# Stacks copied by DMA, another softmax order, and an FFN that loads its transposed input

## The chip, the cores and the metric

The kernel runs on one core of one Trainium2 chip. The metric is the device time of one execution in microseconds; the profile records one more execution instruction by instruction.

## The reference

Three layers work on x of shape (4, 32, 32, 256): four batches of 1024 tokens with 256 channels, all float32. Cut to what matters:

```python
# 1. one-head attention with 32 features, residual
theta, phi, g = xf @ W_theta + b_theta, xf @ W_phi + b_phi, xf @ W_g + b_g
attn = softmax(einsum('bnf,bmf->bnm', theta, phi))
x = x + einsum('bnm,bmf->bnf', attn, g) @ W_out + b_out
# 2. flow attention: 8 heads of 32, all through sums over tokens
t = layernorm(x); q, k, v = split(t @ W_qkv.T); q, k = sigmoid(q), sigmoid(k)
...   # sink, source, competition and allocation per head and token
t = x + (einsum('bhnd,bhde->bhne', q, kv) * sink_incoming * sink_allocation) @ W_proj.T + b_proj
# 3. FFN whose weights are merged for each batch by a gate over 8 experts
x = layernorm(t)
g = mean_over_tokens(relu(x @ gfc1_w.T + gfc1_b) @ gfc2_w.T + gfc2_b)
W1m, W2m = W1 + einsum('be,efd->bfd', g, tv_W1), W2 + einsum('be,edf->bdf', g, tv_W2)
res = x + relu(x @ W1m.T + b1m) @ W2m.T + b2m
out = t + layernorm(res) * lng + lnb
```

## The kernel before

A batch is eight tiles of 128 tokens; a half is four tiles, 512 tokens. Each engine's program is written out by hand, with semaphores between them. A loop body works on three batches at once: the flow attention of batch b ("two" in the code), the first softmax of batch n = b + 1 ("one"), and the loads and projections of batch f = b + 2 ("ahead"). The first batch has a body of its own without "two", the third has no "ahead", the last has only "two".

**Split products.** Float32 products are made of three products in fp32r: a value is rounded into `_hi` by ScalarE and the rest put into `_lo` by VectorE. `xn_hi` and `xn_lo` hold a normalized and transposed batch so; they serve twice in a body, first for the flow attention's input (L1169 with w_qkv), then for the gate's input (L1169 with gfc1).

**Projections.** TensorE makes theta, phi and g of a half (L1179). The scores need the split product in one matmul, so `theta_stack` holds theta_hi, theta_hi and theta_lo in three groups of 32 rows, and `phi_stack` phi_lo, phi_hi and phi_hi. ScalarE writes each hi part twice (L448: g, theta, theta, phi, phi for a half), VectorE the lo parts (L710).

**Softmax.** TensorE makes the scores between the qkv matmuls (L1196), VectorE their maxima (L718). Then TensorE makes them again, transposed and with the maxima taken off (L1218), ScalarE makes the exponentials (L512), TensorE multiplies with g (L1209, one pair of tiles at a time), VectorE adds the exponentials up (L756, sums 1 to 7). Between these stand the steps of batch b: transposes of q and k (L1266, copied out by ScalarE at L455 and VectorE at L657, both with sums), head dots (L1275, copied out at L462 and L680), their transposes (L1284), the reciprocal (L810), weighted sums (L1343 to L1349).

**Batch boundary.** At the end of a body batch b is normalized (xn2, L700), transposed (L1159), split, and run through the gate (L1169, relu at L560); ScalarE's projections of batch f stand around this. Then batch n is normalized (xn1) and transposed for the next body.

**Merge.** 16 tiles of 1 MB of tv_W1 and tv_W2 pass through a ring of four buffers (L318); TensorE multiplies them with the gates (L1452), VectorE adds the base weights (L964).

**FFN.** A step is a half of a batch, eight in all. VectorE normalizes t2 into xc once more (L930), TensorE transposes it (L1461), ScalarE rounds (L570) and VectorE subtracts (L980) into `xc_hi` and `xc_lo`. For j = 0 to 7 a step makes one block of the hidden layer (L1169, six matmuls) and the second layer of the block two earlier (L1476, twelve matmuls); VectorE has the norm of the half before, in pieces (L999 to L1025). GpSimd adds biases to xc for the residual (L399). SyncE issues all large DMAs from one queue, in the order of its program.

## Time and profile before

| | before |
|---|---|
| median of 3 runs | 659.62 us (658.37 to 662.0) |
| profiled execution | 660.71 us, span 659.0 us |
| TensorE matmul busy | 591.7 us (90%) |
| VectorE busy | 437.9 us (66%) |
| ScalarE busy | 287.1 us (44%) |
| DMA traffic | 33.75 MB |

From the start to 392 us the span holds the attentions of the four batches, to 451 us the merge, to 648 us the FFN, then the last half's norm and store. A busy TensorE isn't TensorE at its peak, so the waits and the chain are read rather than the shares. The clock in the profile is the share of full speed that was granted; it has two levels, 1.2 and 2.4 GHz, so 0.50 is the lower one.

### The profile page before, as it was taken

How to read it: one execution, taken by the hardware profiler on the slowest of the kernel's cores; microseconds unless marked ns; L12 is line 12 of the kernel's file. 1: busy time of each engine (PE TensorE's matmuls, PEld its weight loads, DVE VectorE, ACT ScalarE, POOL GpSimd, SP SyncE). 2: the span in 40 equal slices, each digit the busy share in tenths (PEclk: the TensorE clock that was granted, in tenths of full speed). 3: DMA queues.
4: the chain of work that ended last, by engine and by line, in shares of the span. 5: the costliest groups of instructions: out<-in, count | busy, mean ns of one | idle time of the engine just before them, and what ended most of it. 6: DMA issues, size and time to landing. Idle time of an engine off the chain costs nothing.

```text
span 659.0 us, 10308 instructions
## 1 busy us (share of the span) xinstructions
PE 591.7 (90%) x3708; PEld 479.5 (73%) x3708; DVE 437.9 (66%) x1077; ACT 287.1 (44%) x526; POOL 109.4 (17%) x108
## 2 busy tenths in 40 slices
PE   4886989988989889897998789999999999999994
PEld 2443773867837678466775679998898988898894
DVE  2775666786657876669514746774758778777846
ACT  4255565356553574623654230002544444545441
POOL 3200500006000041000300000001713413422400
PEclk9588899998999989999999989997999999999998
DMA  6403000030000000000330037860000000000001
GB/s 187 179 2 127 1 1 1 1 128 0 0 0 0 0 1 0 1 1 0 127 133 1 0 117 259 281 237 0 1 1 33 1 32 32 0 32 32 0 33 64
DMA packets 11303, 33.75 MB, mean 51 GB/s; under 512 B 2012, under 2 KB 4735, under 8 KB 10248
## 3 DMA queue, kind: packets, MB, share of 16 engines
q1 hardware_dynamic: 10168, 33.11, 14.1%
q8 instruction: 19, 0.31, 0.2%
q10 hardware_dynamic: 1104, 0.23, 0.2%
q14 instruction: 12, 0.10, 0.0%
HBM read 29.14 MB, written 4.19 MB: 51 GB/s over the span
## 4 chain that ended last, share of the span: by engine, by line
PE 74%; DVE 11%; ACT 9%; issue 4%; DMA 1%; DVEq 0%; ACTq 0%; POOL 0%
PE ps L1169 25%; PE ps L1476 11%; PE ps L1452 9%; PE ps L1411 4%; PE ps L1159 4%; PE ps L1196 3%; PE ps L1275 2%; PE ps L1209 2%; PE ps L1218 2%; ACT phi_stack L448 2%; PE ps L1232 1%; DVE res L1017 1%; PE ps L1266 1%; DVE qk L853 1%; ACT theta_stack L448 1%
## 5 line engine op out<-in xcount | busy, mean ns | idle before, releaser
L582 ACT ACTIVATE h_hi<-ps,b_now 128x512 fp32r<-128x512 f32 x64 | 43.9, 686 | 84.8 <-PE ps L1169 84.6
L1076 DVE TENSOR_TENSOR h_lo<-h_f,h_hi 128x512 fp32r<-128x512 f32 x64 | 46.1, 721 | 51.8 <-ACT h_f L585 51.8
L1476 PE MATMUL ps<-w_hi,h_hi 128*128 128x256 f32 x256 | 72.3, 282 | 0.3 <-issue 0.3
L1476 PE MATMUL ps<-w_lo,h_hi 128*128 128x256 f32 x256 | 72.4, 283 | 0.0
L1476 PE MATMUL ps<-w_hi,h_lo 128*128 128x256 f32 x256 | 72.4, 283 | 0.0
L399 POOL TENSOR_TENSOR xb<-xc,b_now 128x256 f32<-128x256 f32 x32 | 36.1, 1156 | 167.9 <-DVE xc L930 98.7
L1452 PE MATMUL ps<-gate_pick,tv_ring 128*128 128x128 f32 x512 | 59.1, 280 | 0.9 <-DVE idle L917 0.9
L1452 PEld LDWEIGHTS ps<-gate_pick,tv_ring 128*128 128x128 f32 x512 | 58.9, 196 | 0.9 <-DVE idle L917 0.9
L1169 PE MATMUL ps<-xc_hi,w_hi 128*128 128x512 f32 x128 | 53.1, 415 | 2.4 <-DVE xc_lo L980 2.3
L718 DVE TENSOR_REDUCE neg_halves<-ps 128x1 f32<-128x512 f32 x64 | 40.0, 683 | 21.0 <-PE ps L1196 21.0
L1476 PEld LDWEIGHTS ps<-w_hi,h_hi 128*128 128x128 f32 x256 | 48.8, 191 | 3.5 <-issue 0.7
L1169 PE MATMUL ps<-xc_lo,w_hi 128*128 128x512 f32 x128 | 51.2, 400 | 0.0
L1169 PE MATMUL ps<-xc_hi,w_lo 128*128 128x512 f32 x128 | 50.6, 396 | 0.0
L1476 PEld LDWEIGHTS ps<-w_lo,h_hi 128*128 128x128 f32 x256 | 48.8, 191 | 2.5
L1476 PEld LDWEIGHTS ps<-w_hi,h_lo 128*128 128x128 f32 x256 | 48.8, 191 | 0.0
L390 POOL TENSOR_TENSOR idle_pool<-eps_ln 128x1 f32<-128x1 f32 x4 | 1.1, 264 | 286.4 <-ACT val L560 286.4
L964 DVE TENSOR_TENSOR w_merged<-ps,w_t 128x512 f32 x32 | 35.5, 1123 | 18.6 <-PE ps L1452 18.6
L1169 PE MATMUL ps<-w_qkv_hi,xn_hi 128*128 128x256 f32 (+1 forms) x128 | 44.9, 350 | 0.3 <-DVE xn_lo L644 0.3
L585 ACT ACTIVATE h_f<-ps,b_now 128x512 f32<-128x512 f32 x64 | 43.6, 681 | 0.0
L1169 PE MATMUL ps<-w_qkv_lo,xn_hi 128*128 128x256 f32 (+1 forms) x128 | 43.3, 339 | 0.0
L1169 PE MATMUL ps<-w_qkv_hi,xn_lo 128*128 128x256 f32 (+1 forms) x128 | 43.2, 338 | 0.0
L570 ACT ACTIVATE xc_hi<-ps 128x512 fp32r<-128x512 f32 x16 | 9.4, 596 | 62.2 <-PE ps L1461 62.2
(217 smaller groups left out, 1284.9 us busy)
## 6 DMA issues: line engine op xcount, KB each, us to landing
tv_ring<-in_L_ffn_tv_W_dram SPq DMA_DIRECT2D x16, 1024.0 KB, 5.0
xin<-in_x_dram SPq DMA_DIRECT2D x4, 1024.0 KB, 5.0
t<-in_x_dram SPq DMA_DIRECT2D x4, 1024.0 KB, 7.0
out_dram<-res SPq DMA_DIRECT2D x7, 512.0 KB, 2.7
w_rows<-in_L_ffn_W_dram SPq DMA_DIRECT2D x2, 1024.0 KB
stage<-in_L_attn_W_qkv_dram SPq DMA_DIRECT2D x1, 768.0 KB
out_dram<-xc SPq DMA_DIRECT2D x2, 256.0 KB, 2.3
stage<-in_L_attn_W_proj_dram SPq DMA_DIRECT2D x1, 256.0 KB
```

Of the source, the lines that this page charges most:

```text
L399: nc.gpsimd.tensor_tensor(xb[:, half * HT + i, :], xc[:, i, :], b2_now[:, half, :], ALU.add)
L448: ins = nc.scalar.activation(dst[to, half], ps[rows, i, :], ACT.Identity, bias=bias_tpg[rows, 0:1])
L582: nc.scalar.activation(h_hi[:, j, :], ps[:, j % 2, :], ACT.Relu, bias=b1_now[:, half, j:j + 1])
L585: nc.scalar.activation(h_f32[:, j % 2, :], ps[:, j % 2, :], ACT.Relu, bias=b1_now[:, half, j:j + 1]).then_inc(h_act, 1)
L718: nc.vector.tensor_reduce(neg_halves[:, u // 2, u % 2:u % 2 + 1], ps[:, u % 3, :], AX.X, ALU.max, negate=True).then_inc(max_done, 1)
L964: nc.vector.tensor_tensor(dst, src, base.unsqueeze(2).broadcast_to([P, 4, B, 32]), ALU.add).then_inc(bank_free, 1)
L1076: nc.vector.tensor_tensor(h_lo[:, j, :], h_f32[:, j % 2, :], h_hi[:, j, :].bitcast(F32), ALU.subtract).then_inc(h_split, 1)
L1159: last = tr(ps[:, banks[n], i * P:(i + 1) * P], src[:, half * HT + i, c * P:(c + 1) * P], ident[:])
L1169: last = mm(dst, w, m, start=(i == 0), stop=(i == len(terms) - 1))
L1411: last = mm(ps[:, 4 + t % 4, 0:C], q_t[:, c, t * P:(t + 1) * P], kv_proj[:, c, :], start=(c == 0), stop=(c == CC - 1))
L1452: last = mm(ps[:, 2 * k + g, i * P:(i + 1) * P], rows, gate_pick[:, s].rearrange("p b r -> p (b r)"), start=(s == 0), stop=(s == 1))
L1476: last = mm(ps[:, 4 + 2 * half + i // 2, (i % 2) * C:(i % 2 + 1) * C], hs[:, j, tok], ws[:, j, :], start=(j == 0 and k == 0 and i % 2 == 0 ...
```

## The change

Four things change.

1. ScalarE writes theta_hi and phi_hi once. Two DMAs on SyncE's queue copy them to the other 32 rows when both halves are written; TensorE waits for them ahead of a batch's first score.
2. Softmax order: one copy of transposed q and k goes from ScalarE to VectorE (`T_ACT` 6 to 5); on VectorE the copy of the dots stands ahead of sum 1, and the sums come later; on TensorE the products with g come after odd blocks instead of even ones.
3. At each batch boundary xn_hi and xn_lo of the gate's input are stored to a DRAM buffer, a half at a time. They may be written again when these stores have landed (kept_hi, kept_lo).
4. The FFN's xc_hi and xc_lo are loaded from that buffer. The transposes, roundings and subtractions of xc (L1461, L570, L980) are gone; VectorE still makes xc for GpSimd's residual.

```diff
+    normal_t = nc.dram_tensor("normal_t", [B, 2, 2, P, CC, HALF], F32).ap()
...
+            def copy_stacks(n):
+                sp.wait_ge(stack_hi, 4 * n + 4)
+                for stack, rows, copy in ((theta_stack, THETA_ROWS, PHI_ROWS), (phi_stack, PHI_ROWS, G_ROWS)):
+                    sp.dma_start(stack[copy, :].bitcast(F32), stack[rows, :].bitcast(F32)).then_inc(stack_copied, 16)
+
+            def keep_normalized(b):
+                for half in range(2):
+                    cols = slice(half * HALF, (half + 1) * HALF)
+                    sp.wait_ge(xn2_hi, 4 * b + 2 * half + 2)
+                    sp.dma_start(normal_t[b, half, 0], xn_hi[:, :, cols].bitcast(F32)).then_inc(kept_hi[half], 16)
+                    sp.wait_ge(xn2_lo, 4 * b + 2 * half + 2)
+                    sp.dma_start(normal_t[b, half, 1], xn_lo[:, :, cols].bitcast(F32)).then_inc(kept_lo[half], 16)
+
+            def load_normalized(b, half):
+                cols = slice(half * HALF, (half + 1) * HALF)
+                sp.dma_start(xc_hi[:, :, cols].bitcast(F32), normal_t[b, half, 0]).then_inc(xc_loaded[half], 16)
+                sp.dma_start(xc_lo[:, :, cols].bitcast(F32), normal_t[b, half, 1]).then_inc(xc_loaded[half], 16)
+
+            copy_stacks(0)
             for b in range(B):
...
+                if b == 2:
+                    copy_stacks(1)
                 sp.dma_start(t2[:, b], x_tok[b]).then_inc(t_loaded, 16)
...
+            for b in range(B - 1):
+                keep_normalized(b)
+                if b < B - 2:
+                    copy_stacks(b + 2)
...
             for n in range(2 * FJ):
                 if n == EARLY:
+                    keep_normalized(B - 1)
...
+                if n == FJ:
+                    for half in range(2):
+                        sp.wait_ge(kept_hi[half], 16 * B + 16)
+                        sp.wait_ge(kept_lo[half], 16 * B + 16)
+                    load_normalized(0, 0)
+                if n == FJ + 4:
+                    load_normalized(0, 1)
                 src = tv1[n] if n < FJ else tv2[n - FJ]
...
-            with sp.Fori(0, B - 1) as b:
-                store(b, 0, res[:])
-                store(b, 1, res[:])
-            store(B - 1, 0, res[:])
+            for b in range(B):
+                for half in range(2):
+                    if b < B - 1:
+                        sp.wait_ge(h_ready, (2 * b + half + 1) * FJ)
+                        load_normalized(b + 1, half)
+                    if (b, half) != (B - 1, 1):
+                        store(b, half, res[:])
...
-                for k in pieces:
-                    rows, to, dst = ((G_ROWS, G_ROWS, g_t), (THETA_ROWS, THETA_ROWS, theta_stack),
-                                     (THETA_ROWS, PHI_ROWS, theta_stack), (PHI_ROWS, PHI_ROWS, phi_stack),
-                                     (PHI_ROWS, G_ROWS, phi_stack))[k]
+                for rows, dst in ((G_ROWS, g_t), (THETA_ROWS, theta_stack), (PHI_ROWS, phi_stack)):
...
-                    if not last and j in (5, 6):
-                        round_xc(nb, nh, j - 5)
...
-                        if j in (5, 6):
-                            residue_xc(nb, nh, j - 5)
...
                 if u == 0:
                     pe.wait_ge(stack_lo, n * 4 + 4)
+                    pe.wait_ge(stack_copied, n * 32 + 32)
...
-                    if m >= 2 and m % 2 == 0:
+                    if m >= 3 and m % 2:
                         weighted_values(m // 2 - 1)
...
-                        pe.wait_ge(xc_lo_done, b * 4 + half * 2 + 2)
+                        pe.wait_ge(xc_loaded[half], b * 32 + 32)
...
-                    if not last and j in (4, 5):
-                        transposes_xc(nb, nh, j - 4)
```

ScalarE at a batch boundary, in the loop's body, before (L448 is a projection's copy, L437 the rounding of the transposed xn, L560 the gate's relu, L431 the square root for the next norm):

```order
L448 ACTIVATE g_t<-ps,bias_tpg 32x512
L448 ACTIVATE theta_stack<-ps,bias_tpg 32x512 x2
L437 ACTIVATE xn_hi<-ps 128x512 x4
L448 ACTIVATE phi_stack<-ps,bias_tpg 32x512 x2
L443 REGISTER_ALU
L448 ACTIVATE g_t<-ps,bias_tpg 32x512
L448 ACTIVATE theta_stack<-ps,bias_tpg 32x512 x2
L448 ACTIVATE phi_stack<-ps,bias_tpg 32x512 x2
L560 ACTIVATE val,gate_halves<-ps,gfc_bias 128x512 x2
L431 ACTIVATE std<-mean_var,eps_ln 128x8
```

The same place now (L489, L481, L599 and L473 are these lines there):

```order
L489 ACTIVATE g_t<-ps,bias_tpg 32x512
L489 ACTIVATE theta_stack<-ps,bias_tpg 32x512
L489 ACTIVATE phi_stack<-ps,bias_tpg 32x512
L481 ACTIVATE xn_hi<-ps 128x512 x4
L487 REGISTER_ALU
L489 ACTIVATE g_t<-ps,bias_tpg 32x512
L489 ACTIVATE theta_stack<-ps,bias_tpg 32x512
L489 ACTIVATE phi_stack<-ps,bias_tpg 32x512
L599 ACTIVATE val,gate_halves<-ps,gfc_bias 128x512 x2
L473 ACTIVATE std<-mean_var,eps_ln 128x8
```

Behind the rounding of xn stand three copies instead of seven; the first half's phi has moved ahead of it.

TensorE in the softmax block of the loop's body, before, from the head dots (L1275) to the weighted columns and the second products with g (L1209 is the product with g, L1218 two scores of a block, L1284 the dots' transposes, L1343 the weighted sums):

```order
L1275 MATMUL ps<-qk_t,partner 32x512 x8
L1218 MATMUL ps<-theta_stack,phi_stack 128x512 x2
L1284 MATMUL ps<-ident,dots_t 128x128 x8
L1209 MATMUL ps<-numer,g_tok 32x512 x4
L1218 MATMUL ps<-theta_stack,phi_stack 128x512 x2
L1343 MATMUL ps<-qk,sink_source 32x512 x8
L1218 MATMUL ps<-theta_stack,phi_stack 128x512 x2
L1349 MATMUL ps<-ones,weighted 128x2 x4
L1209 MATMUL ps<-q_t,g_tok 32x512 x4
```

The same stretch now (L1300, L1243, L1309, L1368, L1234, L1374 for these lines):

```order
L1300 MATMUL ps<-qk_t,partner 32x512 x8
L1243 MATMUL ps<-theta_stack,phi_stack 128x512 x2
L1309 MATMUL ps<-ident,dots_t 128x128 x8
L1243 MATMUL ps<-theta_stack,phi_stack 128x512 x2
L1368 MATMUL ps<-qk,sink_source 32x512 x8
L1234 MATMUL ps<-numer,g_tok 32x512 x4
L1243 MATMUL ps<-theta_stack,phi_stack 128x512 x2
L1374 MATMUL ps<-ones,weighted 128x2 x4
L1243 MATMUL ps<-theta_stack,phi_stack 128x512 x2
```

Each product with g has moved behind the next two scores; at the block's end the last two products stand together.

VectorE in the same block, before (L756 is a running sum of the exponentials, L680 the copy of the dots, L810 the reciprocal):

```order
L657 TENSOR_SCALAR qk_t,half_sums<-ps 128x512 x2
L664 SCALAR_TENSOR_TENSOR sums<-half_sums 128x4
L667 TENSOR_TENSOR partner<-sums,blockdiag 128x4x4
L756 TENSOR_TENSOR x_t<-numer 128x1024
L680 TENSOR_SCALAR dots_t<-ps 128x512
L756 TENSOR_TENSOR x_t<-q_t,x_t 128x1024
L810 RECIPROCAL sink_source<-ps 128x8x16
```

And now (L691, L698, L701, L790, L714, L842):

```order
L691 TENSOR_SCALAR qk_t,half_sums<-ps 128x512 x3
L698 SCALAR_TENSOR_TENSOR sums<-half_sums 128x4
L701 TENSOR_TENSOR partner<-sums,blockdiag 128x4x4
L714 TENSOR_SCALAR dots_t<-ps 128x512
L790 TENSOR_TENSOR x_t<-numer 128x1024
L842 RECIPROCAL sink_source<-ps 128x8x16
```

VectorE has three copies of transposed q and k instead of two ahead of the partner sums, and the dots' copy stands ahead of the first sum.

## Rows read from the trace of the kernel before

**Rows 1.** The chain of waits, shares of the span by engine

```profile
PE 74%; DVE 11%; ACT 9%; issue 4%; DMA 1%; DVEq 0%; ACTq 0%; POOL 0%
```

**Rows 2.** The chain in order, in an FFN step: start us, us, what

```profile
494.61 1.39 PE ps L1169 x6
496.00 1.43 PE ps L1476 x12
497.43 0.44 PE ps L1461 x4
...
503.34 0.61 DVE xc_lo L980
```

**Rows 3.** First and last of six FFN steps: length, engines (count), PEclk, DMA, GB/s

```profile
480.10:504.17 24.07, 23.41 (x153) 21.15 (x152) 16.97 (x48) 11.29 (x19) 8.36 (x8) 1.00 0.00 1
...
600.62:624.41 23.79, 23.70 (x153) 21.43 (x153) 18.90 (x50) 11.29 (x19) 7.89 (x8) 1.00 0.06 22
```

**Rows 4.** Timelines of PE and ACT at a boundary with projections: start, us, engine, line

```profile
230.35 0.50 PE L1169 MATMUL ps<-xn_hi,gfc_hi 128*128 128x512 f32 x1 [0.91 <-DVE xn_lo L644]
232.26 1.39 ACT L448 ACTIVATE theta_stack<-ps,bias_tpg 32x512 fp32r<-32x512 f32 x2
238.53 3.32 PE L1159 MATMUL ps<-ident,xn 128*128 128x128 f32 x16 [2.29 <-DVE xn L700]
242.59 0.50 PE L1169 MATMUL ps<-w_qkv_hi,xn_hi 128*128 128x512 f32 x1
```

**Rows 5.** Timelines of PE and DVE at the boundary without projections

```profile
314.10 0.51 PE L1169 MATMUL ps<-xn_hi,gfc_hi 128*128 128x512 f32 x1
315.28 1.27 DVE L644 TENSOR_TENSOR xn_lo<-ps,xn_hi 128x512 fp32r<-128x512 f32 x2
319.98 1.07 PE L1159 MATMUL ps<-ident,xn 128*128 128x128 f32 x8
321.32 2.53 DVE L644 TENSOR_TENSOR xn_lo<-ps,xn_hi 128x512 fp32r<-128x512 f32 x4 [0.20 <-ACT xn_hi L437]
322.66 0.50 PE L1169 MATMUL ps<-w_qkv_hi,xn_hi 128*128 128x512 f32 x1 [0.33 <-DVE xn_lo L644]
```

**Rows 6.** Window in the transposes of rows 4 (PEclk third from the end)

```profile
239.00:240.00 1.00, 1.00 (x7) 0.95 (x6) 0.72 (x4) 0.60 (x1) 0.25 (x2) 0.50 0.00 0
```

**Rows 7.** Timelines of ACT and PE in the softmax block of the second body

```profile
181.43 0.69 ACT L455 ACTIVATE qk_t<-ps,eps_flow 128x512 f32<-128x512 f32 x1
184.17 0.50 PE L1218 MATMUL ps<-theta_stack,phi_stack 112*128 112x512 f32 x1 [1.67 <-ACT numer L512]
187.50 1.09 PE L1284 MATMUL ps<-ident,dots_t 128*128 128x128 f32 x8 [0.31 <-DVE dots_t L680]
201.17 1.06 PE L1209 MATMUL ps<-q_t,g_tok 128*32 128x512 f32 x8 [1.02 <-ACT q_t L512]
```

**Rows 8.** The chain in order, at the start and ahead of the first body

```profile
18.31 0.69 ACT phi_stack L448
20.10 9.47 PE ps L1196 x16
67.47 3.67 PE ps L1159 x16
```

**Rows 9.** DMA issues: engine, count, KB each, median us to landing

```profile
tv_ring<-in_L_ffn_tv_W_dram SPq DMA_DIRECT2D x16, 1024.0 KB, 5.0
out_dram<-res SPq DMA_DIRECT2D x7, 512.0 KB, 2.7
w_out_all<-in_L_conv_W_out_dram SPq DMA_DIRECT2D x4, 32.0 KB, 2.5
b_out_all<-in_L_conv_b_out_dram SPq DMA_DIRECT2D x1, 128.0 KB, 4.7
```

**Rows 10.** Merge: the page's group, then a window of the stage

```profile
L1452 PE MATMUL ps<-gate_pick,tv_ring 128*128 128x128 f32 x512 | 59.1, 280 | 0.9 <-DVE idle L917 0.9
435.00:440.00 5.00, 5.00 (x47) 5.00 (x47) 3.31 (x4) 0.00 (x0) 0.00 (x0) 1.00 0.88 312
```

More of the change, by code:

```diff
@@ L197, in hybrid_kernel @@
             sem, ["x_loaded", "t_loaded", "weights_loaded", "small_loaded", "w_loaded", "stored"])
+        kept_hi, kept_lo, xc_loaded = [[sem(f"{name}{half}") for half in range(2)]
+                                       for name in ("kept_hi", "kept_lo", "xc_loaded")]
         tv_loaded = [sem(f"tv_loaded{i}") for i in range(RING)]
@@ L263, in hybrid_kernel @@
         TOK_BANKS = (6, 4)
-        T_ACT = 6
+        T_ACT = 5
         LAG = 2
@@ L431, in layer_std, with round_transposed @@
                 nc.scalar.activation(dst[:], src[:, :, 1], ACT.Sqrt, bias=eps_ln[:, 0:1]).then_inc(done, 1)
-            def round_transposed(dst, ready, done, first, b):
+            def round_transposed(dst, ready, done, first, b, free=None):
                 for n in range(4):
                     half, c = n // 2, n % 2
+                    if free is not None and c == 0:
+                        act.wait_ge(free[half], b * 16 + 16)
                     act.wait_ge(ready, b * 4 + n + 1)
@@ L487, in act_batches @@
                 if two:
-                    round_transposed(xn_hi, xn1_t_ready, xn1_hi, 4, b)
+                    round_transposed(xn_hi, xn1_t_ready, xn1_hi, 4, b, free=kept_hi)
                 if not two:
@@ L501, in act_batches @@
                 if two:
-                    for g in range(2):
-                        transposed_qk(b, 1, g)
+                    transposed_qk(b, 1, 0)
                 if not two:
@@ L618, in _ @@
             nc.vector.memset(idle[:, 0:1], 0.0).then_inc(gh_done, 4)
+            for half in range(2):
+                nc.vector.memset(idle[:, 1 + half:2 + half], 0.0).then_inc(kept_hi[half], 16)
+                nc.vector.memset(idle[:, 3 + half:4 + half], 0.0).then_inc(kept_lo[half], 16)
             nc.vector.memset(sink_source[:], 0.0).then_inc(consts_made, 1)
@@ L637, in step2, with residues @@
                 step(dve_step2, ins)
-            def residues(hi, lo, hi_done, lo_done, first, b, pieces=range(4)):
+            def residues(hi, lo, hi_done, lo_done, first, b, pieces=range(4), free=None):
                 for n in pieces:
                     half, c = n // 2, n % 2
+                    if free is not None and c == 0:
+                        dve.wait_ge(free[half], b * 16 + 16)
                     cols = slice(half * HALF, (half + 1) * HALF)
@@ L787, in dve_batches @@
                 if two:
-                    residues(xn_hi, xn_lo, xn1_hi, xn1_lo, 4, b)
+                    residues(xn_hi, xn_lo, xn1_hi, xn1_lo, 4, b, free=kept_lo)
                 if one:
@@ L800, in dve_batches @@
                 if two:
-                    for g in range(2, CHUNKS):
+                    for g in range(1, CHUNKS):
                         transposed_qk(b, g)
                     partner_sums(b)
+                    transposed_dots(b, 0)
                     if one:
                         sum_numerators(n, [1])
-                    transposed_dots(b, 0)
-                    if one:
-                        sum_numerators(n, [2])
                     dve.wait_ge(dots_tok, b * 2 + 1)
@@ L949, in _ @@
             normalized_input(0, 0)
+            for half in range(2):
+                dve.wait_ge(kept_hi[half], 16 * B + 16)
+                dve.wait_ge(kept_lo[half], 16 * B + 16)
             for second in range(2):
@@ L1454, in _ @@
                             last.then_inc(merge_ready, 1)
-            def transposes_xc(b, half, c):
-                if c == 0:
-                    pe.wait_ge(xc_ready, b * 2 + half + 1)
-                for i in range(HT):
-                    last = tr(ps[:, 2 + c, i * P:(i + 1) * P], xc[:, i, c * P:(c + 1) * P], ident[:])
-                last.then_inc(xc_t_ready, 1)
             def ffn_output(b, half, j, tiles=range(HT)):
```

43 lines of the change are left out of this document (14 added, 29 removed).

## The prediction

> **What bounds the kernel now.** First the chain of waits, then the same chain in order of time, then the timeline of each engine where the chain leaves TensorE. By the chain TensorE holds 74% of the span, VectorE 11%, ScalarE 9% [rows 1]: TensorE is the bound, and whatever takes work off it, or ends a wait of it, is worth its length. Four places are touched.
>
> In the FFN the chain is a beat of 1.39 us (six first-layer matmuls) and 1.43 us (twelve second-layer ones), broken twice in a step by 0.44 us of transposes of xc, and at the step's end by a wait: VectorE's split of the last transposed piece (xc_lo, L980), late behind the scaling of res [rows 2]. A step without both would be 8 x (1.39 + 1.43) = 22.56 us; six of them take 624.41 - 480.10 = 144.31 us [rows 3].
>
> Between two batches TensorE ends the gate's matmuls, stands 2.29 us for the next batch's xn, and transposes it in 3.32 us; ScalarE has until then been writing projections twice over [rows 4]. The next batch boundary has no projection in it, and there the transposes follow the gate matmuls at once [rows 5].
>
> In the softmax block of a batch TensorE waits 1.67 us for the first exponential, 0.31 us for dots_t and 1.02 us for the last exponential [rows 7]; the other blocks repeat these waits (three blocks in all).
>
> At the start, scores begin 1.1 us after ScalarE's last projection copy, and TensorE's xn transposes of the first batch at 67.47 likewise wait for projection copies [rows 8].
>
> **The change, part by part.** Durations are from the profiled execution: 660.71 us for a span of 659.0; the median of the runs is 659.62, so 1.1 us comes off at the end.
>
> *FFN.* Gone from TensorE: 8 pairs of four transposes at 0.44 us [rows 2]; from ScalarE 16 copies, from VectorE 16 subtractions. For six steps the sum is 144.31 - 6 x 22.56 = 8.95 us, which counts transposes and boundary waits together. The pair ahead of the loop and the pair in the first step add 4 x 0.44 = 1.76 us. Total 10.7 us. What is late next: h_lo of the last hidden block. It has both second-layer and first-layer work of the following step ahead of its use (about 5.6 us of beat), and VectorE was busy only 18.90 us of a 23.79 us step [rows 3] and loses two subtractions of some 0.6 us; so I take no new wait. Were the boundary wait to remain and only the transposes to go, the sum would be 16 x 0.44 = 7.0 us.
>
> The new wait there is xc_loaded. Behind it on TensorE is everything. SyncE issues a half's load when the first layer is done with that half, but stands before it at the store of an earlier half; that store's data is ready about one step later. The load then has most of a 22 us step to land, against 5.0 us for a 1 MB load and 2.7 us for a 0.5 MB store [rows 9]. Nothing to pay.
>
> *Projections.* Two of five ScalarE copies per half go, four per batch at 0.69 + 0.01 us [rows 4]: 2.8 us. In the first batch this makes the last copy end at 16.2 instead of 19.0. But scores now also wait for the two SBUF-to-SBUF DMAs. No such DMA is in the trace; the rows that bound it are 2.5 us (32 KB) and 4.7 us (128 KB, queued behind a 1 MB load) [rows 9]. The queue is empty then, so the former: with the two issued one after the other scores start near 19.1, a gain of 1.0 us (between +1.4 and -0.8). For the second batch qkv work covers the DMAs, and 67.47 comes 2.8 us earlier. SyncE's load of t for the first batch is now behind these copies, which nobody feels: it is read only after the first softmax.
>
> *Batch boundary.* With three copies instead of seven behind the split of xn, ScalarE is free when the gate's first matmuls end, and the boundary becomes the later one's: from the gate's first matmul to the next qkv 322.66 - 314.10 = 8.56 us [rows 5] instead of 242.59 - 230.35 = 12.24 us [rows 4]. That is 3.7 us at each of two boundaries, 7.4 us; some 1.2 us of each is the clock: the sixteen transposes after the 2.29 us gap took 3.32 us at a granted 0.50 (the lower level, 1.2 GHz) [rows 6], the later boundary's eight took 1.07 us. If the gap goes and the clock falls all the same, 2 x 2.5 = 5.0 us are left. The Trainium skill (TensorE: Matmul & The Clock Gate, Part 1) has the low clock as the default state that activity releases; by it the clock should stay up once the gap is gone, and 7.4 stands; a clock that stays low is the case of 5.0.
>
> The new wait is that xn_hi and xn_lo may be overwritten only after their store to DRAM. The tightest is VectorE's third xn_lo: the last store can be issued when the split ends at 315.28 + 1.27 = 316.55, and the buffer is rewritten at about 321.32 + 1.27 = 322.6 [rows 5], 6.0 us later. A 0.5 MB store takes 2.7 us [rows 9], so there is room for two in a row. Behind a late one: VectorE's stack residues, and TensorE's qkv. If all four stores ran one after another from there, 10.8 us, each of three boundaries would lose 4.8 us. I take nothing. The Trainium skill (DMA: Bandwidth & Descriptors, Anatomy of one DMA) warns that completion waits for the write's receipt, longest when the target is HBM, some 2 us plus bytes over 436 GB/s; that makes 3.2 us for such a store, an estimate, and it speaks against the change where several queue up. The 2.7 us of the stores here has that receipt in it.
>
> *Softmax block.* One qk_t copy (0.69 us) moves from ScalarE to VectorE, which was idle there, so the first wait of 1.67 falls to 1.0. dots_t goes ahead of a running sum, and 0.31 is gone. The products with g come one block later each, so the last two stand together while the last exponentials are made: 1.02 falls to about 0.2. Per block 3.00 - 1.2 = 1.8 us, three blocks 5.4 us. Bounds: all three waits gone, 3.0 per block; or VectorE's extra 0.69 us lands in front of the partner sums and nothing else helps, -0.7.
>
> *Merge of the weights.* Two pairs of 0.5 MB loads are put into the ring's queue. TensorE takes 59.1 us for 16 tiles, 3.7 us each, and a tile's load is issued three tiles ahead, 11.1 us; it lands in 5.0 us [rows 9, 10]. One more MB in front costs about 3 us at the stage's 312 GB/s: 8 of 11 us. DMA engines are at 0.88 there, so the cover is thin the second time. I take nothing; without cover 2 x 3.4 us.
>
> Sum: 10.7 + 1.0 + 2.8 + 7.4 + 5.4 = 27.3 us. 660.7 - 27.3 = 633.4 for the profiled one, 632.3 as median.
>
> **Rivals.**
> *The attention part gives less.* The clock stays low (2.4 us less), the softmax order gains only the 0.67 us of the moved copy (3.4 less): about 638. For it: these terms are chains of short waits, where the next one is often close behind. Against: the later boundary shows the very order that is to come.
> *Transfers get in the way.* Stores late by up to 4.8 us at three boundaries, or ring tiles late by 3.4 us twice: 637 to 650. For it: 16 MB of new traffic through DRAM. Against: at the boundaries the DMA engines have nothing else to do.
> *Slower than before: the stores to DRAM become the bound.* At each of three boundaries VectorE and ScalarE stand for the store. The gain is eaten when each loses 27.3 / 3 = 9.1 us, that is when the last store lands 15.1 us after 316.55 instead of 6.0; a batch's 2 MB would then have moved at under 140 GB/s. At 100 GB/s it would be about 6 us more per boundary: 677. Against it: 0.5 MB in 2.7 us, receipt included, and 312 GB/s in the merge.
> *It does not do what it says:* the loads are late because SyncE stands at a store's wait. The FFN would then show an xc_loaded wait at each step; to lose its 10.7 us it would have to be 1.5 us at each of seven, and the load would have to take some 18 us. About 643.
>
> **How the numbers follow.** Forecast (626 to 637): 0.74. Attention part gives less (636 to 642): 0.13. Transfers in the way (637 to 650): 0.07. Loads late in the FFN: 0.03. Slower: 0.03. The range 626 to 642 leaves out the worse half of the transfers, the late loads, the slower case and a little at the low end where all three softmax waits vanish (3.6 us more) or the clock rises earlier in other places. Half a percent, 3.3 us, is about what can be told from no change here: faster 0.95, same 0.02, slower 0.03.
>
> **What would show it.** FFN steps of about 22.6 us without an idle TensorE row at the boundary; if a wait on a DMA named xc_hi or xc_lo stands there, that step is wrong. Boundaries of 8.6 us from the gate's first matmul to qkv, with the xn transposes at clock 1.00. In the softmax block about 1.2 us of idle TensorE. First scores near 19.1; after 20.1 the copies cost more than they save. Merge of 59 us as before; more says that the ring was late. The forecast is wrong if VectorE or ScalarE waits on normal_t for more than a microsecond, or if the span falls by less than 18 us.

## The result, and the profile after

The changed kernel takes 630.86 us, the median of four runs; a run of 837.74 us, at a mean granted clock of 0.645, was in a slow state and is left out of the ratio, and the other three lie between 628.15 and 631.42 us with a median of 630.30. The kernel before took 659.0 us beside it. The ratio is 0.956, 95% interval 0.950 to 0.962. The forecast was 632.3 us, its range 626 to 642. The profiled execution has a span of 629.5 us, 29.5 less than that of before.

The page of the changed kernel: busy time, then the chain's shares, to be read against [rows 1].

```profile
PE 576.3 (92%) x3644; PEld 471.4 (75%) x3644; DVE 434.2 (69%) x1073; ACT 264.9 (42%) x486; POOL 110.6 (18%) x108
...
PE 76%; DVE 9%; ACT 4%; issue 2%; DVEq 0%; POOL 0%; ACTq 0%
```

TensorE is still the bound, and its share has grown: what went was its transposes and its waits for ScalarE and VectorE.

The FFN after, as windows (length; busy time of PE, PEld, DVE, ACT, POOL; PEclk, DMA share, GB/s): the first and the last of six steps, then all six. They answer [rows 3].

```profile
459.79:482.35 22.56, 22.56 (x146) 20.52 (x145) 15.86 (x43) 10.31 (x17) 8.33 (x8) 1.00 0.13 46
572.59:595.15 22.56, 22.56 (x146) 20.52 (x145) 19.00 (x51) 10.31 (x17) 8.35 (x8) 1.00 0.20 70
459.79:595.15 135.36, 135.36 (x866) 123.11 (x865) 107.72 (x285) 61.88 (x102) 50.01 (x48) 1.00 0.20 66
```

Each step is 22.56 us, and TensorE is busy in all of it: 135.36 of 135.36 us. Neither the wait on VectorE of [rows 2] nor a wait on the loads is left.

The batch boundary that [rows 4] show, in PE's timeline after (start, us, engine and line, tiles, idle before it and what ended it):

```profile
215.21 0.50 PE L1193 MATMUL ps<-xn_hi,gfc_hi 128*128 128x512 f32 x1 [0.91 <-DVE xn_lo L678]
...
221.09 1.06 PE L1183 MATMUL ps<-ident,xn 128*128 128x128 f32 x8
222.38 1.07 PE L1183 MATMUL ps<-ident,xn 128*128 128x128 f32 x8 [0.23 <-DVE xn L734]
223.38 0.68 PE L1210 MATMUL ps<-ident,g_t 32*128 32x32 f32 x8
223.99 0.51 PE L1193 MATMUL ps<-w_qkv_hi,xn_hi 128*128 128x512 f32 x1
```

From the gate's first product to qkv it is 8.78 us instead of 12.24. The 2.29 us gap is 0.23, and sixteen transposes take 2.13 us instead of 3.32.

Windows of the same boundary, while the stores to DRAM run (columns as above):

```profile
215.00:218.00 3.00, 2.79 (x12) 2.29 (x13) 3.00 (x15) 2.81 (x5) 0.00 (x0) 1.00 1.00 369
218.00:221.00 3.00, 3.00 (x14) 2.15 (x12) 1.88 (x10) 1.74 (x5) 0.00 (x0) 1.00 1.05 369
221.00:222.00 1.00, 1.00 (x9) 0.86 (x8) 1.00 (x4) 0.87 (x3) 0.01 (x1) 1.00 0.64 131
```

The DMA engines are full until a little before 222 at 369 GB/s (the two stack copies stand behind the four stores), PE's clock stays at 1.00, and no instruction waits for a store.

Where the time went, at marks on TensorE: how many us sooner than before the same work starts (the kernel before at 0). "FFN" has the new FFN alone, "stacks" the stack copies alone, "softmax" the softmax order alone; a second profiled execution of the changed kernel stands beside the first. "End of merge" is the first of the small bias products behind it; where the old FFN is kept, eight transposes of xc, 0.96 us, still stand ahead of that mark.

| start of | FFN | stacks | softmax | changed | changed again |
|---|---|---|---|---|---|
| first scores | -0.1 | 0.8 | 0.3 | 1.0 | 0.9 |
| first xn transposes | 1.3 | 3.7 | 3.0 | 7.6 | 7.5 |
| batch 0 qkv | 1.1 | 4.0 | 2.8 | 8.3 | 8.2 |
| batch 0 output projection | -0.9 | 4.0 | 3.4 | 9.1 | 8.9 |
| batch 1 qkv | -0.8 | 7.4 | 4.5 | 12.5 | 12.4 |
| batch 1 output projection | -0.8 | 7.4 | 7.1 | 15.1 | 15.0 |
| batch 2 qkv | -0.7 | 10.9 | 8.3 | 18.6 | 18.5 |
| batch 2 output projection | -0.7 | 10.9 | 10.8 | 21.0 | 20.9 |
| batch 3 qkv | -0.8 | 10.9 | 9.7 | 21.0 | 20.8 |
| merge | -2.4 | 8.8 | 8.6 | 18.6 | 18.4 |
| end of merge | 0.1 | 8.0 | 8.6 | 18.7 | 18.6 |
| end | 10.4 | 7.8 | 8.8 | 29.5 | 29.4 |

### The profile page after: what moved, and what is told of

Same layout as the page of the kernel before. It is cut to its first block, busy times and chain, and to the rows that moved or that the text cites. A ratio compares the mean times of both kernels' runs of the same rounds, so it can differ in the third digit from the quotient of the medians.

```text
span 629.5 us, 10158 instructions
## 1 busy us (share of the span) xinstructions
PE 576.3 (92%) x3644; PEld 471.4 (75%) x3644; DVE 434.2 (69%) x1073; ACT 264.9 (42%) x486; POOL 110.6 (18%) x108
## 4 chain that ended last, share of the span: by engine, by line
PE 76%; DVE 9%; ACT 4%; issue 2%; DVEq 0%; POOL 0%; ACTq 0%
PE ps L1193 29%; PE ps L1494 14%; PE ps L1477 10%; PE ps L1436 4%; PE ps L1300 2%; PE ps L1183 2%; PE ps L1234 2%; PE ps L1221 2%; PE ps L1243 2%; PE ps L1411 1%; DVE q_t L734 1%; PE ps L1291 1%; PE ps L1368 1%; PE ps L1309 1%; DVE xn L734 1%
## 5 line engine op out<-in xcount | busy, mean ns | idle before, releaser
L1105 DVE TENSOR_TENSOR h_lo<-h_f,h_hi 128x512 fp32r<-128x512 f32 x64 | 47.8, 747 | 46.3 <-ACT h_f L619 46.2
L1477 PE MATMUL ps<-gate_pick,tv_ring 128*128 128x128 f32 x512 | 59.8, 282 | 0.9 <-DVE idle L949 0.9
L537 ACT ACTIVATE qk<-ps 128x512 f32<-128x512 f32 x32 | 19.2, 599 | 31.9 <-PE ps L1193 31.9
```

Of the source, the lines that this page charges most:

```text
L537: nc.scalar.activation(qk[:, t, :], ps[:, 4 + 2 * t % 3, :], ACT.Sigmoid).then_inc(qkv_done, 1)
L1105: nc.vector.tensor_tensor(h_lo[:, j, :], h_f32[:, j % 2, :], h_hi[:, j, :].bitcast(F32), ALU.subtract).then_inc(h_split, 1)
L1477: last = mm(ps[:, 2 * k + g, i * P:(i + 1) * P], rows, gate_pick[:, s].rearrange("p b r -> p (b r)"), start=(s == 0), stop=(s == 1))
```

## Experiments

My theory was that the three parts of the change add up, each by the waits it takes away. The rivals were that a part is worth much more or less than its term because of the clock, and that the stores were close to being a new wait.

**The FFN part alone.** The stack copies on ScalarE and the old softmax order, with these lines kept:

```diff
+ sp.dma_start(normal_t[b, half, 0], xn_hi[:, :, cols]...).then_inc(kept_hi[half], 16)
+ sp.dma_start(xc_hi[:, :, cols]..., normal_t[b, half, 0]).then_inc(xc_loaded[half], 16)
- transposes_xc(nb, nh, j - 4); round_xc(...); residue_xc(...)
```

> The kernel before with the FFN part alone: the normalized input is stored by four DMAs per batch and loaded back, the stacks and the softmax order stay as before. My theory: six steps lose the DVE wait and the transposes and come to 22.56 us each, the first transposes go, so 9 to 11 us are gained (median near 649) and the 12 stores cost nothing, since each lands before its buffer is rewritten. Rival 1 (the loads or stores get in the way): under 5 us gained, with waits on the loads ahead of a step or on the stores at a batch boundary. Rival 2 (the FFN gain is larger because the whole kernel after it shifts): over 14 us.

Measured: 649.17 us beside 658.67 (ratio 0.986, 0.982 to 0.989). By the table everything ahead of the merge is where it was to 2.4 us, and 10.3 us come from the end of the merge on, 11.2 with the transposes that stood ahead of that mark. The theory holds; of the rivals neither shows.

**The stack copies alone.**

```diff
- for k in pieces:  (five copies, two of them to theta_stack and phi_stack a second time)
+ for rows, dst in ((G_ROWS, g_t), (THETA_ROWS, theta_stack), (PHI_ROWS, phi_stack)):
+ sp.dma_start(stack[copy, :]..., stack[rows, :]...).then_inc(stack_copied, 16)
```

> The kernel before with the stack copies alone made by DMA instead of ScalarE; no stores, no loads, softmax order as before. My theory: 1.0 us at the start, 2.8 us at the first batch's projection copies, 3.5 us at each of two batch boundaries: about 10.8 us gained (median near 648). Whether the first batch gains 3.8 in all, or 7.6 as the trace of the changed kernel shows, tells whether the other 3.8 us there belong to the change or to the granted clock: I expect 3.8 at a full clock in 47 to 56 us. Rival 1: the boundaries gain only half, since the next wait (VectorE's residues) ends almost as late: under 7 us in all. Rival 2: the DMA copies land late at the boundaries (a wait on them ahead of the scores): under 7 us, with that wait in the trace.

Measured: 651.03 us (646.77 to 652.89; ratio 0.987, 0.982 to 0.992). The table gives 0.8 us at the start, 2.9 to the first xn transposes, 3.5 at each boundary: 10.9 us by the third batch, as forecast; then 2.9 are lost between batch 3's qkv and the end of the merge, where the clock stands at 0.50 from 384 to 388 and at 0.66 to 0.76 in three windows ahead of it. The first batch gains 3.7 and not 7.6, so the other 3.9 of the changed kernel are not these copies' work. But the clock there was not at 1.00 as I had expected: the output projection took 3.68 us as before.

**The softmax order alone.**

```diff
- T_ACT = 6
+ T_ACT = 5
- if m >= 2 and m % 2 == 0:
+ if m >= 3 and m % 2:
      weighted_values(m // 2 - 1)
  partner_sums(b)
- sum_numerators(n, [1])
  transposed_dots(b, 0)
+ sum_numerators(n, [1])
```

> The kernel before with the softmax order alone (one transposed copy from ScalarE to VectorE, the numerator sums and the weighted values later). My prediction's term was 1.8 us a block, 5.4 in all; the trace of the changed kernel shows 2.5 a block. My theory now: the block gains 2.5 us each, 7.5 in all (median near 652), since PE's waits ahead of its weight loads go along with the waits that stand in PE's rows. Rival 1: only the waits in PE's rows count, 5.4 us. Rival 2: a part of the 2.5 belongs to the stores or the stacks, and this kernel gains under 4 us.

Measured: 649.32 us (ratio 0.986, 0.982 to 0.990). Batches 1 and 2 gain 2.57 and 2.46 us from qkv to the output projection, where 1.8 were predicted. Batch 0 gains only 0.55, since its first qkv products ran at a low clock. And 2.7 us come in the first batch ahead of its xn transposes, where no instruction was taken out.

Another 1.2 us come at each of the two boundaries with projections, which this kernel leaves as they were. TensorE still waits for the next xn there, but its transposes run at full clock: sixteen in 2.1 us instead of the 3.32 of [rows 4]. The timeline of PE and a window:

```profile
231.40 1.06 PE L1156 MATMUL ps<-ident,xn 128*128 128x128 f32 x8 [2.27 <-DVE xn L699]
...
231.00:234.00 3.00, 2.37 (x21) 2.03 (x22) 2.85 (x8) 1.73 (x4) 1.99 (x4) 1.00 0.00 0
```

So the three parts do not simply add up. A boundary gains 3.4 to 3.5 us by the stacks alone, 1.2 by the softmax order alone and 3.46 by both, as each of them takes back the same 1.2 us of clock; the first batch gains 2.9 and 2.7 us by them up to its xn transposes, and 6.6 in the changed kernel. At the end the parts make 27.0 us, the changed kernel 29.5.

What is in the 2.5 us: windows from qkv of batch 1 to its output projection, 267 or 268 matmuls at clock 1.00 in each. In order: the kernel before, the softmax order without the moved copy (an experiment below), the changed kernel.

```profile
157.21:203.19 45.98, 42.55 (x267) 28.33 (x265) 29.00 (x44) 25.11 (x49) 6.53 (x2) 1.00 0.00 0
```

```profile
150.55:194.62 44.07, 41.51 (x268) 28.65 (x266) 29.34 (x45) 25.35 (x50) 7.69 (x2) 1.00 0.00 0
```

```profile
144.67:188.05 43.38, 41.49 (x267) 28.66 (x265) 29.97 (x47) 24.68 (x48) 7.81 (x2) 1.00 0.00 0
```

Length less PE's busy time is what PE waited: 3.43, 2.56 and 1.89 us. The waits fell by 1.54 us, near the 1.8 predicted; another 1.06 is busy time of the same matmuls, 42.55 to 41.49, which a sum of waits leaves out. It comes with the order of the products and not with the moved copy, whose 0.67 us are all wait. Most of it doesn't need fewer waits either: batch 0 of the kernel that has only the values later (an experiment below) waits more, 4.84 us, and has 41.81 us of busy time, where the kernel before has 42.54 and 3.43:

```profile
68.24:114.89 46.65, 41.81 (x268) 28.60 (x266) 28.92 (x44) 25.08 (x49) 4.08 (x1) 1.00 0.00 1
```

The profile models where a matmul ends, so the split between wait and busy time is rough; why the order shortens the busy time is not shown.

**The changed kernel again.** No edit.

> The changed kernel once more, for a second profiled execution. My theory: the median is 628 to 633 us, and the stretches that stood at the lower granted clock (340 to 344, 360 to 364, 373 to 377 and 437 to 443 us) stand elsewhere or at another length, so the 3.7 us that the first batch gained beyond the prediction and the 3.1 us that the last batch and the merge lost are the clock's and vary by 1 to 4 us a stretch. Rival: the low stretches stand in the same places with the same length to 0.3 us, and so belong to the kernel's order of work.

Measured: 630.13 us (627.42 to 631.59; ratio 0.956, 0.952 to 0.960). For the two profiled executions the rival was right. By the table they agree to 0.2 us at every mark, and their low stretches are the same ones. In windows, first 340:344, 360:364, 373:377 and 437:443 of the first execution, then the same of the second:

```profile
340.00:344.00 4.00, 4.00 (x22) 3.83 (x22) 3.86 (x13) 0.00 (x0) 0.00 (x0) 0.59 0.00 0
360.00:364.00 4.00, 3.80 (x20) 3.28 (x18) 3.48 (x10) 2.28 (x4) 0.00 (x0) 0.65 0.32 116
373.00:377.00 4.00, 3.73 (x17) 3.73 (x18) 1.23 (x4) 0.00 (x0) 0.00 (x0) 0.50 0.97 398
437.00:443.00 6.00, 6.00 (x15) 4.69 (x15) 2.31 (x5) 2.84 (x6) 4.00 (x6) 0.50 0.01 3
```

```profile
340.00:344.00 4.00, 4.00 (x23) 3.83 (x22) 3.86 (x12) 0.00 (x0) 0.00 (x0) 0.61 0.00 0
360.00:364.00 4.00, 3.80 (x19) 3.37 (x20) 3.47 (x10) 2.28 (x4) 0.00 (x0) 0.67 0.27 99
373.00:377.00 4.00, 3.55 (x16) 3.56 (x17) 1.41 (x6) 0.00 (x0) 0.00 (x0) 0.50 1.02 416
437.00:443.00 6.00, 6.00 (x15) 4.51 (x15) 2.13 (x5) 2.67 (x6) 3.82 (x5) 0.50 0.01 3
```

Both have a mean clock of 0.958 (631.42 and 631.59 us). The five other executions that compare were only timed, and have 0.962 or 0.963 and 627.42 to 630.65 us; so it is not shown that every execution has all of these stretches.

**The transposes put back, as work that nobody waits for.**

```diff
+ def dead_transposes(b, half, c):
+     for i in range(HT):
+         tr(ps[:, 2 + c, i * P:(i + 1) * P], ident[:], ident[:])
+ if not last and j in (4, 5):
+     dead_transposes(nb, nh, j - 4)
```

> The changed kernel, with the 64 transposes on PE put back into the FFN part as work whose result nobody reads (a constant is transposed into two free banks, no wait, no copy): eight at j = 4 and 5 of seven steps, eight ahead of the loop. It tells how much of the FFN's 10.3 us is PE's own work and how much the wait on VectorE and the new place of the work. My theory: each pair costs its PE time of 0.87 us, a step goes from 22.56 to 23.43 us, and the FFN loses 7.0 us (median near 637.5); the other 3.3 us are the DVE wait of 0.61 a step that stays away. Rival 1: the transposes fill waits of PE and cost nothing (under 2 us), the gain was the wait on the split. Rival 2: they push PE out of step with VectorE and a new wait appears, over 9 us.

Measured: 638.55 us (ratio 0.969, 0.965 to 0.973), span 637.3. A step in the window view:

```profile
461.17:484.60 23.43, 23.43 (x154) 21.37 (x153) 15.27 (x42) 10.29 (x18) 8.31 (x8) 1.00 0.14 45
```

23.43 us, busy throughout, as forecast. From the first output product to the end the kernel loses 6.3 us for seven pairs. So of the 10.1 us that the FFN part alone gains in that stretch 6.3 are PE's own work; the rest, 3.8 us, is the wait on VectorE and what hung on it.

**Each store made twice.**

```diff
  sp.dma_start(normal_t[b, half, 0], xn_hi[:, :, cols]...).then_inc(kept_hi[half], 16)
+ sp.dma_start(normal_u[b, half, 0], xn_hi[:, :, cols]...).then_inc(kept_hi[half], 16)
- act.wait_ge(free[half], b * 16 + 16)
+ act.wait_ge(free[half], b * 32 + 16)
```

> The changed kernel with each store of the normalized input made twice (the second into another buffer in DRAM), so that 4 MB instead of 2 MB leave at each boundary and the split waits for both. My theory: the stores had 2.3 us to spare at the boundaries with projections, twice the bytes take 5.7 us more at the 364 to 378 GB/s seen, so VectorE and then PE wait about 3.4 us at each of the two boundaries and 2 to 5 us at the third, with the releaser DMA in the rows of the split: 7 to 12 us slower (median near 640). Rival 1: the stores have far more to spare than that and nothing changes (within 1.5 us). Rival 2: a store's bytes leave its source early and the wait is shorter than the traffic says: 2 to 5 us.

Measured: 641.23 us (ratio 0.973, 0.970 to 0.977), 11.1 more than the changed kernel's 630.13. VectorE's timeline at the three boundaries:

```profile
150.34 1.29 DVE L681 TENSOR_TENSOR xn_lo<-ps,xn_hi 128x512 fp32r<-128x512 f32 x2 [3.21 <-DMA normal_u<-xn_lo]
...
233.09 1.29 DVE L681 TENSOR_TENSOR xn_lo<-ps,xn_hi 128x512 fp32r<-128x512 f32 x2 [2.84 <-DMA normal_u<-xn_lo]
...
314.99 1.29 DVE L681 TENSOR_TENSOR xn_lo<-ps,xn_hi 128x512 fp32r<-128x512 f32 x2 [4.03 <-DMA normal_u<-xn_lo]
```

Waits of 3.2, 2.8 and 4.0 us. In the changed kernel the last single store of the second boundary is issued at 217.70 and lands 3.5 us later, and the split of the third and fourth piece starts near 223.8: 2.6 us to spare, 2.1 at the other two boundaries, which twice the bytes use up. The mechanism of the slower rival is real; its price is not reached with the bytes stored once.

**One copy moved from ScalarE to VectorE, nothing else.**

```diff
- T_ACT = 6; for g in range(2): transposed_qk(b, 1, g)         (ScalarE)
+ T_ACT = 5; transposed_qk(b, 1, 0)                            (ScalarE)
+ for g in range(1, CHUNKS): transposed_qk(b, g)               (VectorE)
```

> The kernel before with one of the six transposed copies of a batch taken from ScalarE to VectorE, and nothing else of the softmax order. The whole order gave 2.5 us a block. My theory: the copy alone takes 0.67 us off ScalarE ahead of the numerators and so 0.67 us off the 1.67 us wait, about 0.7 us a block; the other 1.8 us come from the values and sums being later. Rival: the copy alone is all of it, 2 us or more a block. A sum of this and the next run far from 2.5 means that the two need one another.

Measured: 658.92 us beside 659.4 (ratio 0.999, 0.997 to 1.002): no gain that could be told. In batch 1 the first wait fell from 1.67 to 0.99 us and the block by 0.67, as the theory says. Where the clock fell instead it went again: batch 2 began its qkv at 0.50 (window 242:246) and lost 1.0 us, batch 0 lost 1.4 in the same way (0.50 in 71:75).

**The weighted values one step later, nothing else.**

```diff
- if m >= 2 and m % 2 == 0:
+ if m >= 3 and m % 2:
      weighted_values(m // 2 - 1)
```

> The kernel before with the weighted values alone one step later on PE (after the odd score blocks instead of the even ones), the copies and the sums as they were. My theory: the wait of 1.02 us on the last numerator and part of the switches between kinds of work go, about 1 to 1.8 us a block. Rival 1: nothing, since PE then only waits at another place (under 0.3 us a block). Rival 2: slower, since the numerators' four slots come free later and ScalarE waits for them (the block 0.5 us longer or more).

Measured: 664.47 us beside 659.4 (ratio 1.010, 1.007 to 1.013): slower. PE's waits in batch 1, from qkv to the output projection:

```profile
PE ps L1218 <- ACT numer L512: 1.7, 1, 1.7
PE ps L1343 <- DVE sink_source L810: 1.5, 1, 1.5
PE ps L1275 <- DVE partner L674: 1.1, 1, 1.1
PE ps L1284 <- DVE dots_t L680: 0.3, 1, 0.3
PE ps L1218 <- ACT q_t L512: 0.3, 1, 0.3
```

The wait for the last exponential fell from 1.02 to 0.3, but PE now reaches the products with sink_source and partner sooner, and on VectorE these stand behind running sums that wait for exponentials: 1.5 and 1.1 us, where before there were 0.28 and none. After the first of these PE's clock was at 0.57 (window 187:191). I had looked for the cost in the numerators' slots; it was VectorE's order.

**Values and sums later, no copy moved.**

```diff
- if m >= 2 and m % 2 == 0:
+ if m >= 3 and m % 2:
  partner_sums(b)
- sum_numerators(n, [1])
  transposed_dots(b, 0)
- sum_numerators(n, [2])
+ sum_numerators(n, [1])
```

> The kernel before with the values one step later on PE and the numerator sums one step later on VectorE, but no copy taken from ScalarE. The copy alone gave 0.7 us in one block and nothing in the whole; the values alone made the two blocks 2.3 and 3.8 us longer, since PE then waited for VectorE's sink_source and partner, which stood behind a sum that waits for a numerator. My theory: the two orders belong together, so this kernel gains 1.8 us in each of the blocks of the second and third batch (2.5 less the copy's 0.67). Rival 1: without the copy ScalarE stays late and the gain is under 0.5 us a block. Rival 2: all of the 2.5 us come from the orders.

Measured: 649.12 us beside 659.79 (ratio 0.984, 0.980 to 0.988). The blocks of batches 1 and 2 gain 1.91 and 1.82 us, the one of batch 0 1.89. The theory holds: the two orders give 1.9 together, the copy 0.7 on top of them (44.07 and 43.38 us in the windows above), and the later values need the later sums. Whether the sums alone would gain was not run. Yet as a whole it is as fast as the full softmax order (649.32): that one lost in batch 0 at a low clock what the copy gave.

**The small bias products ahead of the merge.**

```diff
+ for j in range(FJ): mm(ps[:, 7, ...], hidden_chunk(b1_rows[:], j), gates[:], ...)
+ for b in range(B): mm(ps[:, 5 + b // 2, ...], gates_wide[:, b, :], b2_rows[:], ...)
  pe.wait_ge(small_done, 1)
  (merge)
- (the same 24 products)
```

> The changed kernel with the 24 small bias products moved from between the merge and the FFN to ahead of the merge, where PE waits 0.87 us for VectorE anyway. In the changed kernel they take 4.1 us after the merge and the first six products of 128x512 run at a granted clock of 0.50 (18 of them 7.0 us instead of 4.2). My theory: the clock fell because of these small products, so the FFN starts at full clock: from the merge's end to the first output product 4.3 instead of 11.1 us, and 3 to 4 us more ahead of the merge, so 3 to 4 us gained in all (median near 627). Rival 1: the clock falls at the same place without them, 1 us gained or less. Rival 2: the low clock moves with them into the merge and costs there what it saves here: within 1 us.

Measured: 632.29 us (627.76 to 632.68; ratio 0.957, 0.954 to 0.960): no faster than the changed kernel. The timeline and two windows of PE:

```profile
374.33 3.76 PE L1469 MATMUL ps<-b_rows,gates_wide 9*128 9x256 f32 x8
...
374.00:378.00 4.00, 4.00 (x11) 2.80 (x10) 0.33 (x2) 0.00 (x0) 0.00 (x0) 0.50 0.87 355
438.00:443.00 5.00, 4.45 (x18) 3.23 (x18) 2.39 (x10) 2.53 (x4) 4.14 (x6) 1.00 0.01 3
```

The FFN does start at full clock, its first output product 5.1 us after its first product instead of 7.0, and 6.7 us after the merge's end instead of 11.0. But ahead of the merge the clock is low, as it was there without them, and the products pay for it: the eight larger ones take 3.76 us instead of 2.33, and the gate's first product to the merge 14.0 us instead of 10.7. From the gate to the FFN's first output 2.0 us are won, less than expected. The first batch lost more than that, in code that is the same as in the changed kernel: its first projection took 4.75 us instead of 3.65, and its later one ran partly at a low clock.

**The first batch's copies on VectorE, with the biases ahead.**

```diff
- copy_stacks(0)
+ nc.vector.tensor_copy(stack[copy, half], stack[rows, half]...).then_inc(stack_copied, 8)
```

> The kernel of the run before this one (biases ahead of the merge), and the first batch's four stack copies made by VectorE instead of two DMAs. In the changed kernel PE waits 2.46 us there for the copy of phi_stack; four copies of 32x512 on VectorE beside its four residues end about 1.1 us sooner. My theory: the first scores start at 17.9 instead of 19.0 us, 1.1 us gained beside the run before, unless the granted clock, which stands at 0.50 there, shifts. Rival: VectorE's copies delay its residues and its copy of g, and the scores start no sooner (within 0.3 us).

Measured: 630.2 us (629.1 to 633.81; ratio 0.955, 0.952 to 0.958). In the timelines of the changed kernel and of this one, the first scores:

```profile
19.03 9.52 PE L1221 MATMUL ps<-phi_stack,theta_stack 96*128 96x512 f32 x16 [2.46 <-DMA phi_stack<-phi_stack]
```

```profile
18.27 4.14 PE L1223 MATMUL ps<-phi_stack,theta_stack 96*128 96x512 f32 x7 [1.61 <-DVE phi_stack L748]
```

0.76 us sooner, of 1.1 expected; gone again by the first xn transposes (61.10 against 59.86), since the transposes of xin and the projection ahead of them took 7.5 us instead of 5.8 (clock 0.61 in 50:53). Neither version beats the changed kernel.

**The kernel before again.** No edit.

> The kernel before once more, for a second profiled execution. The two executions of the changed kernel agreed to 0.2 us at every mark, also in the stretches of low clock. My theory: the same holds here up to the merge, with the low stretch at 47 to 56 us in its place (0.62, 0.81 and 0.76), so that the 2.9 us which the first batch gained beyond the sum belong to the order of the work. Rival: the stretch is missing or shorter by 1 us or more, and the 2.9 us were this execution's.

Measured: a span of 659.0 us, the same, and every mark within 0.15 us. The first batch's low stretch (47:50, 50:53, 53:56), in this execution:

```profile
47.00:50.00 3.00, 2.24 (x12) 2.12 (x14) 0.82 (x1) 0.60 (x1) 0.00 (x0) 0.65 0.01 3
50.00:53.00 3.00, 3.00 (x23) 2.32 (x19) 0.00 (x0) 0.00 (x0) 0.00 (x0) 0.78 0.00 0
53.00:56.00 3.00, 3.00 (x20) 2.63 (x21) 2.54 (x10) 1.85 (x4) 0.00 (x0) 0.79 0.00 0
```

It is in its place. All kernels with the values one step later (the softmax order, values alone, values and sums, and everything built on the changed kernel) take 2.00 us for the 16 products of the first output projection; all with the old order (before, twice; FFN alone; stacks alone; the copy alone) take 3.58 to 3.68. One edit, the values alone, switches it. The transposes of xin and the projection behind them do not follow that order: they take 5.8 us at full clock with the old order too (FFN alone, the copy alone), and 7.5 us with the new one in the two kernels that have the biases ahead.

## Why the prediction came out as it did

The time missed by 1.4 us, 2.0 against the median of three, with terms that missed by more and cancelled; that it came so close is partly luck.

| step | predicted | changed kernel |
|---|---|---|
| FFN, from the merge's last product | 10.7 | 11.6 |
| start, first scores | 1.0 | 1.0 |
| first batch's projection copies | 2.8 | 6.6 |
| two batch boundaries | 7.4 | 6.9 |
| three softmax blocks | 5.4 | 5.8 |
| merge | 0 | -0.7 |
| last batch, up to the merge | 0 | -2.4 |
| first xn transposes to qkv | 0 | 0.7 |
| sum | 27.3 | 29.5 |

*FFN*: right in kind and near in size; 22.56 us a step, no wait in its place. From the first output product to the end 10.2 us are gained, where the working had 9.8; the first transposes were worth 0.96 instead of 0.88; the remaining 0.5 us lie between them, where part of the work runs at a low clock. The loads land in 4.7 and 5.5 us, the ring's tiles in 7.2 instead of the 5.0 of [rows 9], still ahead of their use: the merge takes 59.8 us instead of 59.1 [rows 10], but no instruction waits for a tile, and the loss is the clock's. The FFN part alone puts the same loads into the ring's queue and takes 57.4 us at full clock. Windows of the merge, the changed kernel and the FFN part alone:

```profile
373.27:433.08 59.81, 59.80 (x513) 59.69 (x513) 40.41 (x50) 0.00 (x0) 0.00 (x0) 0.96 0.74 271
```

```profile
394.31:451.75 57.44, 57.44 (x513) 57.32 (x513) 40.51 (x50) 0.00 (x0) 0.00 (x0) 1.00 0.78 285
```

*First batch*: the term was right for what it named (2.9 us with the stacks alone) and left out 3.8 us more. Of these, 3.4 us lie in the output projection, the transposes of xin and the projection (7.8 against 11.2 us) and are their clock. The later values raised it in the output projection (1.7 us); what raised it in the other two (1.7 us) is open, as they don't follow that order in the other kernels. The working took rows at a low clock as they stood and never asked whether an edit ahead of them would change it.

*Boundaries*: the same move as on paper, 3.46 us each instead of 3.7. The missed piece is the 0.68 us of g transposes, which the boundary without projections in [rows 5] does not have; a wait of 0.33 us for xn_lo stands there instead. Taking one boundary's length for another's needs their instructions compared. The clock stayed at 1.00 once the gap had gone. That agrees with the Trainium skill (TensorE: Matmul & The Clock Gate, Part 1), by which the low clock is the default and activity releases it. But the gap by itself doesn't bring the clock down, as the working took it: with the softmax order alone, and with values and sums, the gap of 2.3 us is still there and the transposes behind it run at 1.00. Which of the two kept the clock up in the changed kernel, the closed gap or the order ahead of it, is not separated; each alone gives the 1.2 us.

*Softmax block*: the step was mis-sized, 1.8 us for 2.5. The first wait fell to 1.0 us, the one for dots_t went and the last fell to 0.3, much as the working had them; the wait for sink_source grew from 0.28 to 0.59, which it had not, so in all the waits fell by 1.5 us. The working had no term for the 1.1 us of busy time that went with the new order. The sum looks close (5.4 and 5.8) only because the first qkv products of batch 0 ran at a clock of 0.60 and 0.54 and took 1.8 us back there. The working credited the copy, the dots and the values with a wait each; the runs show that they do not come apart like that: the values alone cost time, the copy alone gives 0.7 in its block.

*Last batch*: 2.4 us are lost from batch 3's qkv to the merge, in code that the change leaves alone but for four stores. From the products of qk and val to the gate it takes 23.3 us instead of 22.5, from there to the merge 10.7 instead of 9.4, with the low stretches 340:344, 360:364 and 373:377 above. The kernels of the experiments lie between 22.1 and 23.9 in the first of these and between 9.4 and 10.7 in the second (the two with the biases there aside), with no relation to the part that they change; the kernel with the biases ahead, which has the changed kernel's program up to the gate, takes 22.5 in the first. The prediction had no term for this.

*Stores*: costed at nothing, rightly, but with less to spare than the working said. The rewrite is some 6 us behind the last split, as counted; the last store, though, lands behind the three ahead of it, 3.9, 3.5 and 4.0 us after its issue at the three boundaries instead of the 2.7 of [rows 9]. An estimate by the Trainium skill (DMA: Bandwidth & Descriptors, Anatomy of one DMA) was 3.2 us for one store alone; that section has its figures from DMAs that GpSimd issues, and these are SyncE's. The first store of a row agrees with it at two boundaries (3.1 us; 3.7 at the other). The last of four in a queue takes longer, and it decides. The range of that rival (4.8 us a boundary if all four ran one after another) is about what the doubled stores cost, 3 to 4 us of VectorE's wait.

*What stays open*: why the clock is low in one order of the work and not in another. In the first output projection PE has waited 0.81 us for ScalarE in all the kernels, and between the kernel before and the one with the values alone what precedes that wait differs only in the order of a few products. The FFN began at a low clock behind the bias products and at full clock without them, but ahead of the merge the clock is low with them and without them. No run separates the order from its lengths. Nor is the order all: the first projection, which is the same work in the changed kernel and in the one with the biases ahead, took 3.65 and 4.75 us.

## What to carry to other kernels

Work out a change by the waits it removes, but list the stretches at a low granted clock beside them: here they moved between 2 and 4 us at a time, in places that no edit touched, as much as the terms themselves. Reorder two engines together when one waits for the other in program order: the values alone cost 1%, with the sums they gained 1.9 us a block. When a new transfer must beat a rewrite, compare the last of the queued transfers with the rewrite, not one transfer.

## What was not expected of the hardware

- The granted clock is low in the same stretches, to 0.2 us, in two profiled executions of each of two kernels. Another order of the work can move them: the first output projection takes 2.00 us in nine executions with the values later and 3.58 to 3.68 in five with the old order.
- The same gap of 2.3 us ahead of the same transposes stands before a clock of 0.50 in one kernel (sixteen in 3.32 us) and of 1.00 in another (2.1 us).
- A 128 KB copy from SBUF to SBUF over 32 partitions lands in 2.8 to 2.9 us, as the changed kernel's page has it, with 512 KB stores at 3.8:

```profile
normal_t<-xn_hi SPq DMA_DIRECT2D x8, 512.0 KB, 3.8
normal_t<-xn_lo SPq DMA_DIRECT2D x8, 512.0 KB, 3.8
...
theta_stack<-theta_stack SPq DMA_DIRECT2D x4, 128.0 KB, 2.9
phi_stack<-phi_stack SPq DMA_DIRECT2D x4, 128.0 KB, 2.8
```

- The same 267 matmuls at the same clock were 1.06 us shorter in the profile's busy time in another order, 0.7 us of it also where the waits between them grew.
